# Two-layer attention CIN tower: one step's work on TensorE and ScalarE in another order

**Trace summary.** The page is one execution under the profiler, slowest core; times in us unless marked ns, Lnnn a source line. Parts: engine busy times, 40 slices in busy tenths (PEclk is TensorE's granted clock), DMA queues, the critical chain, the costliest instruction groups (busy, mean ns, idle before and its releaser), DMA issues. The chain is left out here.

```text
span 2817.3 us, 86706 instructions
## 1 busy us (share of the span) xinstructions
PE 2566.9 (91%) x32220; PEld 1884.6 (67%) x32220; DVE 2114.9 (75%) x1564; ACT 1814.9 (64%) x4246; POOL 1948.7 (69%) x1489
## 2 busy tenths in 40 slices
PE   0499999999999999999999999999999999993689
PEld 0367777777777767766767777667777777761587
DVE  2488898888888888887888888878888888872100
ACT  0277777777777777776777777767777777772001
POOL 6799877777989866677989767678998677640000
PEclk9899999999999999999999999999999999996799
DMA  4867766766677666666677666666776667668770
GB/s 121 118 157 167 176 167 163 169 170 168 157 174 172 164 161 174 165 159 163 166 163 173 158 165 171 161 157 168 167 165 172 170 159 170 169 166 145 144 135 0
DMA packets 888063, 444.41 MB, mean 158 GB/s; under 512 B 601940, under 2 KB 884644, under 8 KB 886357
## 3 DMA queue, kind: packets, MB, share of 16 engines
q1 hardware_dynamic: 881077, 435.33, 64.3%
q0 software_dynamic: 6560, 3.39, 1.3%
HBM read 242.74 MB, written 206.65 MB: 160 GB/s over the span
## 5 line engine op out<-in xcount | busy, mean ns | idle before, releaser
L620 DVE TENSOR_TENSOR ex<-ex,ps_r 128x2000 f32<-128x2000 f32 x512 | 1114.9, 2219 | 216.6 <-ACT ps_r L698 214.0
L678 ACT ACTIVATE ex<-ps_phi 128x400 f32<-128x400 f32 x2560 | 1134.0, 519 | 104.1 <-PE ps_phi L795 103.4
L795 PE MATMUL ps_phi<-t_rows,reused 128*128 128x200 bf16 x5120 | 649.1, 255 | 68.9 <-ACT ex L678 43.7
L858 PE MATMUL ps_o<-reused,xt 128*128 128x200 f32 x3328 | 674.2, 342 | 0.0
L806 PE MATMUL ps_z<-ex,zsel 128*32 128x200 f32 x10240 | 646.9, 342 | 0.2 <-ACT ex L678 0.2
L507 POOL TENSOR_TENSOR reused<-reused 128x1600 f32<-128x1600 f32 x128 | 464.7, 3630 | 250.1 <-DVE reused L650 249.2
L795 PEld LDWEIGHTS ps_phi<-t_rows,reused 128*128 128x128 bf16 x5120 | 455.1, 122 | 269.6 <-ACT ex L678 172.9
L858 PEld LDWEIGHTS ps_o<-reused,xt 128*128 128x128 f32 x3328 | 554.1, 193 | 2.2
L687 ACT COPY xt<-ps_phi 128x384 f32<-128x384 f32 (+2 forms) x512 | 246.5, 481 | 284.2 <-PE ps_phi L848 281.9
L824 PE MATMUL ps_s<-ex,vst 128*32 128x200 f32 x8192 | 403.2, 338 | 25.3 <-DVE ex L620 24.8
L848 PE MATMUL ps_phi<-ident,reused 128*128 128x128 f32 (+1 forms) x1664 | 292.9, 290 | 128.6 <-POOL reused L507 116.6
(11 more groups left out here) (71 smaller groups left out, 1745.0 us busy)
## 6 DMA issues: line engine op xcount, KB each, us to landing
scr_r<-rz SPq DMA_DIRECT2D x128, 800.0 KB, 4.5
r_rows<-scr_r SPq DMA_DIRECT2D x256, 400.0 KB
t_rows<-scr_t SPq DMA_DIRECT2D x128, 400.0 KB, 4.2
reused<-scr_d SPq DMA_DIRECT2D x512, 80.0 KB
scr_t<-t_split SPq DMA_DIRECT2D x256, 150.0 KB
scr_s<-s_st SPq DMA_DIRECT2D x512, 50.2 KB
scr_t<-t_split SPq DMA_DIRECT2D x128, 100.0 KB
scr_d<-in_blank SPq DMA_DIRECT2D x2, 5280.0 KB, 23.5
```

The lines of the kernel that those rows point to most:

```text
L620: nc.vector.tensor_tensor(e, e, ps_r[qh][:, 0:2 * G].unsqueeze(1).to_broadcast([P, FG, 2 * G]), ALU.mult).then_inc(norm_done, 1)
L678: nc.scalar.activation(ex[par][:, j, 2 * qh:2 * qh + 2, :].rearrange("p q g -> p (q g)"), slot("p", p)[:, 0:2 * G], ACT.Exp).then_inc(ex_r ...
L795: mm = nc.tensor.matmul(slot("p", p)[:, i * G:i * G + G], a_diag[par][:, q * KH + kh, fg:KL * F:FG], t_rows[par][:, q * KH + kh, :], start ...
L858: mm = nc.tensor.matmul(ps_o[:, 0:J], xt[:, g, i * P:i * P + P], cw0_sb[:, ct, :], start=(ct == 0), stop=(ct == CT - 1))
```

**Old kernel.**

- time, median of 3: 2799.69 us (2798.38 to 2805.77)
- profiled execution, its own time: 2819.37 us
- profiled execution, span: 2817.3 us
- mean granted TensorE clock: 0.976
- TensorE matmul busy: 2566.9 us (91%)
- TensorE weight load busy: 1884.6 us (67%)
- VectorE busy: 2114.9 us (75%)
- GpSimd busy: 1948.7 us (69%)
- ScalarE busy: 1814.9 us (64%)
- TensorE matmul busy, 1000 to 1400 us: 389.29 of 400 us

**Computes.**

```python
def _cin(inputs, params):            # inputs: 512 x 40 x 32
    res = inputs
    for wq, wk, wv, cw in params:    # two layers; f: 40 fields, g: 40, then 200
        phi = jnp.einsum('bfk,bgk->bkfg', inputs * wk, res * wq)
        alpha = jax.nn.softmax(phi, axis=2)
        x = alpha * jnp.transpose(inputs * wv, (0, 2, 1))[:, :, :, None]
        out = jnp.einsum('bkc,cj->bjk', x.reshape(Bb, Kk, -1), cw[0])
        outs.append(out)
        res = out
    return jnp.concatenate(outs, axis=1).sum(axis=-1)
# then: relu(h @ W_top1 + b_top1), relu(h @ W_top2 + b_top2), h @ W_top3
```

**Patch.** Both engines' lists for one tick are put in another order, and `ORDER` follows it; no matmul, copy or transfer is added or removed. Logits 0 and 1 now open TensorE's tick. The transposes 1 and 2 follow each other, transpose 3 moves behind logits 15, and the first-layer groups 0, 1 and 2 stand between the logits from 13 to 17. The denominators 4 to 9 come together at the end, and the weighted sum `sum_k(m, .., 0, ..)` comes behind them instead of ahead of the last two. The other weighted sums move forward. ScalarE's copy of the first layer's output (`out0`) now comes behind two transposed groups instead of one, and its four spread copies stand behind exponentials 11, 14, 16 and 19. A wait of `turn` on `xt_sb` is dropped, and `free` is written for any order.

```diff
-ORDER = ([("x", 0), ("p", 0), ("p", 1), ("x", 1), ("p", 2), ("p", 3), ("x", 2), ("p", 4), ("p", 5), ("x", 3)]
-         + [("p", i) for i in range(6, NPAIR)])
+ORDER = [("p", 0), ("p", 1), ("x", 0), ("p", 2), ("x", 1), ("x", 2), ("p", 3), ("p", 4), ("p", 5), ("p", 6), ("p", 7), ("p", 8),
+         ("p", 9), ("p", 10), ("p", 11), ("p", 12), ("p", 13), ("p", 14), ("p", 15), ("x", 3), ("p", 16), ("p", 17), ("p", 18), ("p", 19)]
```

```diff
                 def free(kind, i):
-                    at_ = ORDER.index((kind, i))
-                    was, w = ORDER[(at_ - ROT) % len(ORDER)]
...
+                    for at_ in range(ORDER.index((kind, i)) - ROT, -2 * len(ORDER), -ROT):
+                        was, w = ORDER[at_ % len(ORDER)]
+                        back = -(at_ // len(ORDER))
+                        if was == "x" and on(c, l - back):
+                            pe.wait_ge(xt_sb, after(c, l, TG, w + 1 - TG * back))
+                            return
+                        if was == "p" and on(c, n - back):
+                            pe.wait_ge(ex_ready, after(c, n, NPAIR, w + 1 - NPAIR * back))
+                            return
...
                     if g == 0:
                         pe.wait_ge(x_ready, after(c, l, 1, 1))
-                    pe.wait_ge(xt_sb, after(c, l, TG, g))
                     free("x", g)
```

More of the change, by code:

```diff
@@ L700, in spread @@
                                    ).then_inc(rrep_ready, 1)
+                if on(c, n):
+                    exps(0, 1)
                 if on(c, l):
@@ L704, in tick @@
                 if on(c, n):
-                    exps(0, 1)
+                    exps(2)
+                if on(c, l):
+                    turned(1)
                 if on(c, o):
@@ L710, in tick @@
                 if on(c, l):
[L711 to L715, removed]
                     turned(2)
                 if on(c, n):
-                    exps(4, 5)
+                    exps(3, 4)
                 if on(c, a):
@@ L722, in tick @@
                     nc.scalar.activation(x, x, ACT.Exp).then_inc(l0_exp, 1)
-                if on(c, l):
-                    turned(3)
                 if on(c, n):
-                    exps(6, 7)
+                    exps(5, 6, 7, 8)
                 if on(c, k):
@@ L732, in tick @@
                     nc.scalar.copy(s_st[:, :, 0:G], ps_s[:, 0:2 * G].rearrange("p (r g) -> p r g", r=2)).then_inc(s_sb, 1)
+                if on(c, n):
+                    exps(9, 10, 11)
+                if on(c, m):
+                    spread(m, 0)
+                if on(c, n):
+                    exps(12, 13, 14)
+                if on(c, m):
+                    spread(m, 1)
+                if on(c, n):
+                    exps(15)
+                if on(c, l):
+                    turned(3)
+                if on(c, n):
+                    exps(16)
+                if on(c, m):
+                    spread(m, 2)
+                if on(c, n):
+                    exps(17, 18)
                 if on(c, o):
@@ L740, in tick @@
                 if on(c, n):
[L741 to L754, removed]
+                    exps(19)
                 if on(c, m):
@@ L869, in sum_out0 @@
                     mm.then_inc(z0_ps, 1)
+                if on(c, n):
+                    logits(0, 1)
                 if on(c, l):
                     turn(0)
-                if on(c, n):
-                    logits(0, 1)
                 if on(c, o):
                     layer1(o, 3)
+                if on(c, n):
+                    logits(2)
                 if on(c, l):
                     turn(1)
[L879 to L883, removed]
                     turn(2)
                 if on(c, n):
[L886 to L890, removed]
+                    sum_f(n, ex[par], 0)
                 if on(c, n):
[L892 to L896, removed]
+                    logits(3, 4)
                 if on(c, k):
                     sum_k(k, par, 1, range(Q))
-                if on(c, o):
-                    sum_out0()
+                if on(c, n):
+                    logits(5, 6, 7)
+                if on(c, n):
+                    sum_f(n, ex[par], 1)
                 if on(c, k):
@@ L905, in tick @@
                     logits(8, 9, 10)
+                if on(c, n):
+                    sum_f(n, ex[par], 2)
+                    sum_f(n, ex[par], 3)
+                if on(c, n):
+                    logits(11, 12, 13)
+                if on(c, l):
+                    layer1(l, 0)
+                if on(c, n):
+                    logits(14, 15)
                 if on(c, l):
                     layer1(l, 1)
+                    turn(3)
                 if on(c, n):
-                    sum_f(n, ex[par], 3)
-                    logits(11, 12, 13)
+                    logits(16)
                 if on(c, l):
@@ L914, in tick @@
                 if on(c, n):
+                    logits(17, 18, 19)
+                if on(c, n):
                     sum_f(n, ex[par], 4)
-                    logits(14, 15, 16)
+                if on(c, o):
+                    sum_out0()
+                if on(c, n):
                     sum_f(n, ex[par], 5)
                     sum_f(n, ex[par], 6)
-                    logits(17, 18, 19)
                     sum_f(n, ex[par], 7)
+                    sum_f(n, ex[par], 8)
+                    sum_f(n, ex[par], 9)
                 if on(c, m):
                     sum_k(m, 1 - par, 0, range(Q))
-                if on(c, n):
-                    sum_f(n, ex[par], 8)
-                    sum_f(n, ex[par], 9)
             pipeline(pe, tick)
```

**Outcome.** Run time went down by 1.7%.

| | before | after |
|---|---|---|
| time, median | 2802.72 us (4 runs, 2798.38 to 2805.77) | 2753.72 us (4 runs, 2750.37 to 2755.86) |
| ratio after to before | | 0.9825, 95% interval 0.9805 to 0.9846 |
| profiled execution, span | 2817.3 us | 2753.3 us |
| TensorE matmul busy | 2566.9 us | 2491.1 us |
| VectorE busy | 2114.9 us | 2118.5 us |

A forecast was written before the change was run, and what follows sets the result against it. The prediction took two side-by-side loops of nearly 19.1 us, TensorE's own work list and a loop through the transfers, as the bound. Gains of 40 and 10 us less 5 us lost made 45 us: 2755 us, between 2690 and 2825.

The forecast's parts named there:

- The reciprocal's wait: VectorE's reciprocal waits 0.31 us a step for the last denominator; moving the weighted sum behind saves 40 us over 128 steps.
- TensorE's list: TensorE's weight loads wait 1.05 us a step for ScalarE's exponentials; filler removes perhaps half, transfers hide most: 10 us gain.
- The loop through the transfers: From VectorE's reciprocal through store, load, spread copies and three normalisations to the next reciprocal; nearly one 19.1 us step.
- Logits opening the step: Logits 0 and 1 start TensorE's step, where they already waited now and then for their operand's load: 5 us lost.
- The way to a slower kernel: ScalarE copies the first-layer result later, delaying the next logits' operand: 0.25 us a step would give about 2830 us.

**Why the prediction came true, and which step of it did not.**

The prediction said 2755 us, faster; the kernel took 2753.72 us, ratio 0.9825 (0.9805 to 0.9846), 49 us less. The direction is earned in part, since it picked the move without which nothing is gained. That the number is right within 2 us is luck: its main term is wrong and its second is too small. It counted 40 us because VectorE's reciprocal would no longer wait 0.31 us a step for the last denominator.

**The main cause.** Two things together, and neither pays in full without the other. First, the reciprocals' store and load start earlier against those of the next logits' operand. The reciprocal starts 1.13 us ahead of the tick's first matmul, where before it started 0.22 us behind it, and the load of the operand starts 12.84 us behind the first logits instead of 13.90 (medians). With the weighted sum alone put back ahead of the last two denominators, the kernel lost 69 us, more than the whole gain (ratio 1.0071); with the reciprocal merely computed twice, so that its store starts 1.25 us later, it lost 56 us (1.0026). Second, TensorE's own list became shorter. The denominators and weighted sums use tiles of 32 columns, the rest of 128; each change to 32 columns and back costs 0.27 to 0.29 us, and the new order has five such pairs in a step instead of seven. The commonest step fell from 18.41 to 17.95 us. With two pairs put into the changed kernel, and the bundle of last denominators kept nearly whole, its commonest step went from 17.95 to 18.48 us and the kernel from ratio 0.9825 to 0.9896. So 20 of the 49 us hang on the shorter list, and 29 us (18 to 40 by the interval) stay when the list is as long as before. That these 29 us come from the earlier transfers fits the two runs that made them late; no run gave the earlier transfers alone to a kernel whose last denominators do not wait for ScalarE.

**The reciprocal's wait, 0.31 us a step, 40 us: failed.** It was read as time of the loop from one reciprocal through the transfers to the next, and that loop was taken to set every step. In the kernel before, with only the weighted sum moved behind the denominators, VectorE's wait was gone in full, and the kernel took 1.0027 of before, not 0.986. Its commonest step was 18.89 us, against 18.41, because TensorE now waited at the last two denominators for ScalarE's last exponentials, 30.4 us over the run at the denominators where it had waited 0.2. And in the changed kernel the wait was not gone: the mean from the end of the third normalisation to the reciprocal fell from 0.36 to 0.17 us only. What the move does bring is the earlier start of the transfers.

**TensorE's list, half of its 1.05 us of waits a step gained, but counted as 10 us because the loop would hide the rest: misread and mis-sized.** The profile put 22.0 us of idle weight loads in 400 us down to ScalarE's exponentials. Of these, 20.6 us are 63 gaps, nearly all of 0.32 us, each right behind denominators, where TensorE goes back from 32 to 128 columns; in the changed kernel the same gaps are named "issue". They were changes of tile shape, which the prediction did not see. What TensorE waits otherwise in the commonest step did not shrink (0.34 us before, 0.46 us after); the two pairs less gave 0.59 us. And the loop hides less than was thought: with ScalarE's first spread copy moved behind one more exponential (0.45 us) the ratio was 0.9797 (0.9745 to 0.9850), no slower.

**The loop through the transfers: right for part of the steps.** It is real, but it binds where the transfers are late. A step is the longer of the two limits, and 33 of 127 distances between reciprocals of the changed kernel still take over 18.85 us, where before there were 53. The fall is outside the steps in which GpSimd issues gathers of embeddings: there 10 of 74 are that long, where before 30 were (mean 18.25 us, before 18.91). In the 52 steps with gathers 22 are, as before (mean 18.92 us, before 19.16; the last distance, the end of the pipeline, is left out). What makes each of them long was not tested.

**Logits opening the step, 5 us lost to the wait for their operand: right in kind.** TensorE's wait for that load rose from 24.0 to 37.8 us over the run.

**The way to a slower kernel, a later copy of the first-layer result: began, and was made good.** The copy was feared to bring the operand of the next logits late. VectorE's first use of that copy moved from 3.07 to 3.43 us behind the first logits. But from the store of the operand to the issue of its load it now takes 4.71 us instead of 6.14 (medians); the load of the reciprocals starts 2.61 us ahead of that store instead of 1.41 us.

**What to carry to other kernels.**

Before a wait is counted as gain, find what else ends at the same place: here the reciprocal waited 0.31 us behind the normalisation for the last denominator, and taking that away showed a wait for the last exponential. Look at the distances from step to step rather than their mean, and take the commonest length, not the median of a spread: here the steps at the commonest length were set by TensorE's list, the longer ones not, and a change of one limit is worth only its share of the steps. Look at the length of the gaps behind a name as well: 63 gaps of nearly the same 0.32 us are no wait for an engine whose work ends now sooner, now later. Count how often TensorE's list goes between 32-column and 128-column tiles, put such work into few bundles, and place the last bundle where it also covers another engine's tail.

**What the runs showed of the hardware.**

Going over to a 32-column tile costs TensorE 93 ns and coming back about 115 ns, at a granted clock of 1.00 (2.4 GHz) in the stretch from 1000 to 1400 us, beside each of the three kinds of 128-column work here. With the late starts right behind the changes (26 ns, and 36 or 56 ns) a pair costs 0.27 to 0.29 us; two pairs added made the commonest step 0.53 us longer. In the profile this is no idle time of the matmuls but sits in their modelled ends. The weight loads behind the change carry it as a gap: 0.32 us on the way back, 0.24 us on the way from the first layer to 32 columns and 0.17 us from transposes, put down to "issue" or to whichever engine's semaphore came last. So TensorE's matmuls were busy 389.29 of 400 us before and 387.78 of 400 us after, although the commonest step is 2.5% shorter: that share did not tell that the list could be made shorter.
